# The product of attention weights and V moves from VectorE to GpSimd

### What is the reference?

```python
# attention branch: n = 4 positions, b = 4096, ch = 1024, hd = 64
qkv = xn @ Wqkv.T + bqkv
q, k, v = heads(split(qkv, 3))
scores = mask + hd ** -0.5 * einsum('bnd,bmd->bnm', q, k)   # mask is 0 for 4 positions
attn = softmax(scores, axis=-1)
s = einsum('bnm,bmd->bnd', attn, v).reshape(n, b, ch) @ Wproj.T + bproj
# gate branch
logits = (xn @ sel_w.T + sel_b).reshape(4, 4096, 1024, 8)
f = (xn @ comp_w.T + comp_b)[argmax(logits over 8)]
out = x + s * silu(f)
```

### What was edited?

The weights-V product is issued on GpSimd. The sum behind it waits by `later` for that product, so for the GpSimd instruction after it. The GpSimd pad, which was issued once per iteration (at the last query position), is issued after each Q-K product. The `qkv` buffer is freed by the GpSimd product as well.

```diff
             emit_pad()
             last_qk_pool = None
+            last_av_pool = None
             for n_ in range(NSEQ):
...
                 last_qk_pool = tq
+                emit_pool_pad()
                 td = s.emit("dve", lambda e, pp=pp, n_=n_: e.tensor_reduce(
                     out=sc4[:, n_, :, :].transpose([0, 2, 1]),
...
                     axis=AX.X, op=ALU.add), waits=[later(tq)], inc="dve")
                 prod_free[pp] = td
-                if n_ == NSEQ - 1:
-                    emit_pool_pad()
...
-                tm = s.emit("dve", lambda e, v_all=v_all, a_n=a_n:
+                tm = s.emit("pool", lambda e, v_all=v_all, a_n=a_n:
                             e.tensor_tensor(
                     out=avm[:].rearrange("p (m h d) -> p m h d",
                                          m=NSEQ, d=HD),
                     in0=v_all, in1=a_n, op=ALU.mult),
-                    waits=[avm_free, tA], inc="dve")
+                    waits=[avm_free, tA], inc="pool")
+                last_av_pool = tm
...
-                ta = s.emit("dve", _avred, waits=[tm, later(aout_free[it])],
+                ta = s.emit("dve", _avred,
+                            waits=[later(tm), later(aout_free[it])],
                             inc="dve")
                 avm_free = ta
...
-            qkv_free[it] = [later(last_qk_pool), avm_free]
+            qkv_free[it] = [later(last_qk_pool), later(last_av_pool),
+                            avm_free]
```

### What does the profiler show before the change?

One profiled execution on the slowest core, in us unless ns is written; L12 is line 12 of the kernel. 1 busy time (PEld: TensorE's weight loads), 2 busy tenths in 40 slices (PEclk: granted clock), 3 DMA queues, 4 the chain that ended last, 5 costly groups with the idle time before them and its releaser, 6 DMA issues.

```text
span 2052.3 us, 18303 instructions; the slowest of 8 cores (2045.4 to 2052.3 us)
## 1 busy us (share of the span) xinstructions
PE 1552.1 (76%) x6066; PEld 602.2 (29%) x6066; DVE 1149.6 (56%) x1445; ACT 342.3 (17%) x907; POOL 130.4 (6%) x49
## 2 busy tenths in 40 slices
PE   2227999999999999999999999981554365534059
PEld 0102333333333333333333333330221121111023
DVE  2223666666666666666666666618556755775425
ACT  3332011011101101101110110221121122112110
POOL 0000000000000000000000000011321232033000
PEclk9999999999999999999999999995777676766579
DMA  2224023113113202311210220000000000000146
GB/s 72 62 72 154 32 82 103 41 62 103 62 42 103 93 31 82 103 42 62 83 63 24 79 83 1 0 1 0 0 0 0 0 1 0 0 0 0 31 154 225
DMA packets 20869, 110.31 MB, mean 54 GB/s; under 512 B 2324, under 2 KB 2324, under 8 KB 12584
## 3 DMA queue, kind: packets, MB, share of 16 engines
q1 hardware_dynamic: 18472, 100.75, 15.3%
q10 hardware_dynamic: 2304, 8.39, 1.0%
HBM read 100.75 MB, written 8.39 MB: 53 GB/s over the span
## 4 chain that ended last, share of the span: by engine, by line
PE 68%; DVE 13%; issue 10%; POOL 3%; DMA 3%; ACT 3%; DVEq 0%; ACTq 0%; POOLq 0%; SPq 0%
PE ps L280 23%; PE ps L270 22%; PE ps L414 6%; PE ps L276 5%; PE ps L284 5%; DVE scF L451 4%; DVE scF L466 3%; POOL pav L443 3%; PE ps L563 3%; DVE pav L496 3%; ACT padt L90 2%; DMA stag<-wp 1%; PE pt L190 1%; PE ps L420 1%; PE ps L570 1%
## 5 line engine op out<-in xcount | busy, mean ns | idle before, releaser
L280 PE MATMUL ps<-wscb,xnT 128*128 128x512 bf16 x2048 | 488.2, 381 | 11.8 <-ACT padt L90 11.8
L270 PE MATMUL ps<-wscb,xnT 128*128 128x512 bf16 x2048 | 488.8, 382 | 10.5 <-ACT padt L90 10.5
L414 PE MATMUL ps<-wqb,xnT 128*128 128x512 bf16 x768 | 209.8, 422 | 193.8 <-ACT qkv L425 193.8
L288 DVE TENSOR_REDUCE miscF<-ps 128x64 f32<-128x512 f32 x256 | 177.1, 692 | 221.3 <-PE ps L280 221.3
L296 DVE SCALAR_TENSOR_TENSOR miscB<-miscB,ps 128x512 bf16<-128x512 bf16 x256 | 176.1, 688 | 210.6 <-PE ps L270 209.9
L251 ACT CAST wscb<-stag 128x2048 bf16<-128x2048 f32 x64 | 121.5, 1898 | 881.4 <-DMA stag<-ws 444.3
L280 PEld LDWEIGHTS ps<-wscb,xnT 128*128 128x128 bf16 x2048 | 179.8, 98 | 255.8 <-issue 75.2
L270 PEld LDWEIGHTS ps<-wscb,xnT 128*128 128x128 bf16 x2048 | 179.9, 98 | 254.7 <-issue 74.4
L443 POOL TENSOR_TENSOR pav<-qkv 128x2048 bf16<-128x2048 bf16 x32 | 129.1, 4046 | 1765.4 <-ACT padt L90 1665.2
L291 DVE TENSOR_TENSOR miscB<-ps,miscF 128x512 bf16<-128x512 f32 x256 | 177.1, 692 | 29.4 <-DVE miscF L288 3.7
L302 DVE TENSOR_REDUCE Fg<-miscB 128x64 bf16<-128x512 bf16 x256 | 175.6, 686 | 26.8 <-DVE miscB L296 0.5
(11 more groups left out here) (52 smaller groups left out, 608.4 us busy)
## 6 DMA issues: line engine op xcount, KB each, us to landing
stag<-ws SPq DMA_DIRECT2D x32, 1024.0 KB, 5.7
stag<-wc SPq DMA_DIRECT2D x32, 1024.0 KB, 5.4
stag<-wq SPq DMA_DIRECT2D x24, 512.0 KB, 4.9
miscF<-x SPq DMA_DIRECT2D x16, 512.0 KB, 3.7
xre<-x SPq DMA_DIRECT2D x16, 512.0 KB, 4.9
out<-outs ACTq DMA_DIRECT2D x16, 512.0 KB, 5.1
stag<-wp SPq DMA_DIRECT2D x8, 512.0 KB, 3.7
miscF<-b SPq DMA_DIRECT2D x16, 4.0 KB
```

Of the source, the lines that this page charges most:

```text
L270: tok = s.emit("pe", lambda e, k=k, t=t, wpar=wpar, psS=psS: e.matmul(psS[:], xnT[:, k, t * 128:(t + 1) * 128], wsb[:, wpar, k, :], start= ...
L280: tok = s.emit("pe", lambda e, k=k, t=t, wpar=wpar, psC=psC: e.matmul(psC[:], xnT[:, k, t * 128:(t + 1) * 128], wcb[:, wpar, k, :], start= ...
L288: t_M = s.emit("dve", lambda e, psS=psS: e.tensor_reduce(out=selM[:], in_=psS[:].rearrange("p (o w) -> p o w", w=8), axis=AX.X, op=ALU.max ...
L414: s.emit("pe", lambda e, k=k, t=t, fo=fo, bank=bank: e.matmul(ps[bank][:], xnT[:, k, t * 128:(t + 1) * 128], wqb[:, k, fo * 512:(fo + 1) * ...
```

### How fast was the old version?

| | before |
|---|---|
| time, median of three runs | 2054.13 us |
| profiled execution: time | 2053.89 us |
| profiled execution: span of the slowest core | 2052.3 us |
| TensorE busy | 1552.1 us (76%) |
| VectorE busy | 1149.6 us (56%) |
| ScalarE busy | 342.3 us (17%) |
| GpSimd busy | 130.4 us (6%) |
| L443, Q-K product on GpSimd | 32 x 4046 ns |
| L496, weights-V product on VectorE | 32 x 2292 ns |
| L504, sum over positions on VectorE | 32 x 3614 ns |

### What happened to the run time?

New time over old: 1.0398, so slower.

| | before | after |
|---|---|---|
| time, median of 10 runs each | 2053.98 us | 2135.3 us |
| ratio, 95% interval | | 1.0398 [1.0386, 1.0409] |
| profiled execution: time | 2053.89 us | 2135.41 us |
| profiled execution: span of the slowest core | 2052.3 us | 2133.8 us |
| VectorE busy | 1149.6 us | 1017.0 us |

The change made the kernel slower by 81.3 us (4%). Some executions run slower with the granted clock of one half of the chip lowered; one kernel of the experiments, the second, has a single execution without this, so its time comes without an interval, but the undisturbed halves of its other three have cores of 2098 to 2108 us, against 2098 to 2105 in that one.

A forecast was written before the change was run, and what follows sets the result against it. It took the stretch from an iteration's first Q-K product to its last exponential as the bound: 61.4 us against 49.3, 12.1 more; seven iterations 85, the first about 6, the tail 2: +93, 2147 us, range 2118 to 2180.

The forecast's parts named there:

- What bounds the stage: Attention phase: first Q-K product to last exponential, 49.3 us, is what the change acts on, lengthening it to 61.4.
- Four serial positions: Attention phase: the query positions no longer overlap, 16.2 us each; three before the last exponential, 48.6 us.
- The mis-sized term: Weights-V product on GpSimd, within each position: 4.03 us, half of the pair's 8.05, if it runs like the Q-K product.
- the handovers: Between dependent instructions within one query position: about 0.3 us in the 16.2.
- the 4.3 that it gave for the softmax: Within one position, from the start of the score sum to the end of the softmax: 4.3 us.
- The first exponential: ScalarE, each iteration's start: held by the transposes' copies, which end some 12.8 us after the Q-K product starts.
- the tail: After the seven iterations and the first: 2 us more, a product of 4.03 us for 2.29.
- Gains inside the loss: Attention phase: two gains already counted in the +93 us, an earlier first score sum and an undisturbed short subtraction.
- an earlier first score sum: VectorE, iteration start: the first score sum starts one product earlier, a gain already in the sum.
- a subtraction that no longer runs beside GpSimd: VectorE, softmax: the short subtraction no longer runs beside GpSimd, a gain already in the sum.
- The other side: Moved product on GpSimd: about 2.3 us, 31 give back 54 us, 2093 us; within 2% 0.07, faster 0.03.

The follow-up runs named there:

- one kernel of the experiments, the second: The changed kernel with the weights-V product back on VectorE, the change's order forced on it by waits: 2106.53 us.

### Why was the prediction right?

The main cause of the 81 us is the order of the work. The weights-V product was put on an in-order GpSimd queue in front of the next Q-K product, and the wait for it, `later(tm)`, is a wait for the instruction after it, which is that Q-K product. So the sum over positions, and behind it the next position's score sum, waited for a product that they could have run beside. With one GpSimd pad put behind the moved product, which makes the sum wait for its own product and for nothing else, the kernel took 2052.2 us instead of 2135.3, although the product was still on GpSimd. The cost of a slower engine is the smaller part: with the product back on VectorE but the same order forced by waits, the kernel took 2106.5 us, so 52.5 of the 81.3 us were there without it. The change's pads by themselves, put into the kernel before (2054.0 us) with no work moved, gave 2036.9. Four kernels that all have these pads show the two costs apart:

| | product on VectorE | product on GpSimd |
|---|---|---|
| its sum waits for the product alone | 2036.9 us | 2052.2 us |
| its sum waits for the next Q-K product | 2106.5 us | 2135.3 us |

The order costs 70 to 83 us, the slower engine 15 to 29.

- **What bounds the stage.** The prediction took the stretch from an iteration's first Q-K product to its last exponential as what sets the attention phase, since ScalarE copies the next projection's banks only behind that exponential. The trace agrees: the stretch grew from 49.3 to 60.0 us in the iteration read, and by 81.5 us over all eight; the stretch from that exponential to the next Q-K product stayed at 20 to 21 us. TensorE's waits for these copies rose from 193.8 to 263.7 us.
- **Four serial positions.** It forecast 16.2 us for a position, with no overlap of GpSimd and VectorE. It was 15.55 us, and in it each engine stood idle for 7.9 us while the other worked. The mis-sized term is the moved product: put at 4.03 us, like the Q-K product of the same size, it took 3.64. The rest is the handovers from one instruction to the one that waits for it, taken a quarter of a microsecond too high: some 0.4 us, part of it in the 4.3 that it gave for the softmax, which its rows put at 4.15; they came to 0.12. Over 24 positions the 0.65 us are 15 us.
- **The first exponential.** In the seven iterations behind the first it was to come 12.8 us after the first Q-K product, held by the copies of the transposes; it came 13.2 to 13.5 us after it in those seven, because the last four transposes themselves waited for the late sum of the iteration before (in one iteration TensorE stood 0.99 us ahead of the first of them and 0.59 ahead of the others). Seven iterations of 0.4 us gave back 3 of those 15 us. By parts, it forecast 85 us for seven iterations, 6 for the first and 2 for the tail, +93; the stretches grew by 76.6 and 4.9 us, and what follows the last exponential did not grow (134.8 us before, 134.6 after).
- **Gains inside the loss.** It counted two in its sum, an earlier first score sum (VectorE's sum over the head dimension) and a subtraction that no longer runs beside GpSimd. The first shows with the change's pads alone in the kernel before: 2036.9 us, 17 less. The second shows in the traces: the softmax's subtraction took 3.85 us twice in each iteration before, and 0.19 us each time after. What it alone is worth in time was not measured.
- **The other side.** The way to end not slower was a product as fast on GpSimd as on VectorE, 2.3 us. It took 3.64, and even with the 2.29 us of VectorE the order alone kept 52.5 us (2106.5 us). The prediction's time for that case, 2093 us, was too low: it took 31 products of 1.74 us each off the path, and the traces have 24 positions on it, which by its own sum gives 2105.
- **TensorE's clock** is no part of it: the granted mean fell from 0.904 to 0.889 on the profiled cores, but the projections' matmuls did not grow (208.6 us busy against 209.8), so TensorE lost its time in waits.

The product's price has a page in the Trainium skill: "GPSIMD Engine Reference", section "Elementwise — side-by-side cycle accounting", gives 4497 ns for a two-input add over 2048 fp32 elements on GpSimd against 2293 ns on VectorE, a ratio of 1.96. The trace agrees in the direction and in VectorE's number (2292 ns for this bf16 product), and differs on GpSimd: 3637 ns, a ratio of 1.59.

### What carries over to other kernels?

Before work is moved to an idle engine, write down the order of that engine's queue and ask of every wait which instruction it is met by: a wait of the kind "one instruction later" turns into a wait for whatever comes next on that queue, here 4 us of foreign work, and a pad of 0.1 us cured it, though not the cost of the slower engine, 15 us against the kernel with the pads and no move. An engine's idle share did not foretell this move: VectorE was rid of 133 us of work and the kernel grew by 81 us, because what counted was the chain from one iteration's first product to its last exponential. A pad that lets a wait end earlier can be worth more than a change of engine: 17 us here, with no work moved.

### What did the runs show of the hardware that was not expected?

Two GpSimd products with the same sizes and types take different times: the Q-K product 4.05 us, whose second operand repeats 4 times along the outermost of its three free axes, and the weights-V product 3.64 us, whose second operand repeats 64 times along the innermost axis. Each kept its time in every kernel that ran it there (the Q-K product 4046 to 4054 ns, the weights-V product 3637), the Q-K product also beside a VectorE sum. The access pattern is the plain difference; which part of it sets the time was not tried.

A short VectorE operation with two inputs lasted until GpSimd's product had ended, and one with a single input kept its time. In the kernel before, the subtraction of the softmax, 0.19 us elsewhere, met a Q-K product twice in each iteration:

```profile
1599.02 4.05 POOL L443 TENSOR_TENSOR pav<-qkv 128x2048 bf16<-128x2048 bf16 x1 [2.54 <-DVE scF L451]
...
1599.27 3.85 DVE L466 TENSOR_TENSOR scF<-scF 128x32 f32<-128x32 f32 x1
```

With only the change's pads added to it, the same subtraction (there L465) took 3.85 us, from 1533.27 to 1537.12, beside a Q-K product that ended at 1537.07, and 1.27 us in another place, where the product that it met had 1.2 us to go; the 32 score sums of that kernel, with one input, some of them beside a product, kept their 2278 ns. This bears out the Trainium skill, "SBUF — State Buffer", section "Who interferes with whom", which says that a VectorE instruction with two SBUF inputs contends with a GpSimd instruction that reads SBUF, and one with at most one SBUF input, outside the 2-port modes, does not. In the changed kernel the two never met (193 ns a subtraction), and that is part of the gain inside its loss; in the one with a pad put behind the moved product neither (193 ns too).
